# The third cross attention of a transformer kernel, reordered as a stream over heads

### Which function is being tuned?

```python
b, n, _ = x.shape                       # 8, 512
m = latents.shape[1]                    # 256
h, d = (NUM_HEADS, HEAD_DIM)            # 8, 64
scale = d ** (-0.5)
xn = layer_norm(x, gamma_x, beta_x)
ln = layer_norm(latents, gamma_l, beta_l)
q = (ln @ Wq).reshape(b, m, h, d)
kv_x = xn @ Wkv
k_x, v_x = (kv_x[..., :INNER], kv_x[..., INNER:])
kv_l = ln @ Wkv
...
k_x = rope_rotate_k(k_x)
...
k = jnp.concatenate([k_x, k_l], axis=2)     # 768 keys
v = jnp.concatenate([v_x, v_l], axis=2)
sim = jnp.einsum('bhid,bhjd->bhij', q, k)
attn = jax.nn.softmax(sim, axis=-1)
out = jnp.einsum('bhij,bhjd->bhid', attn, v)
out = jnp.transpose(out, (0, 2, 1, 3)).reshape(b, m, INNER)
return out @ Wo
```

### Which lines change?

The row-wise scores are now computed once, with both parts of the queries. The maximum is the bias of a row-wise exponential, which also gives the row sums. GpSimd divides the rows, TensorE transposes them (96 transposes a batch), and ScalarE copies them out of one PSUM bank. V becomes the stationary operand, with the 256 query columns moving; the two heads of a pair write the two halves of the partitions of one bank, so the result comes out transposed. Scores run two heads ahead, across batches. The copies of the high queries go from VectorE to GpSimd, those of the high keys from VectorE to ScalarE; the GpSimd copies of keys and the DMA go.

```diff
-        V2 = sb("l2_V", [P, 2, KB2, H2, HD2 + 1], at=l2)
+        V2 = sb("l2_V", [P, 2, KB2, H2, HD2], at=l2)
...
+        NP2 = 4
+        P2 = sb("l2_P", [P, NP2, QT, NK2], at=l2)
+        PT2 = sb("l2_PT", [P, NP2, KB2, SQ], at=l2)
+        nm2 = sb("l2_nm", [P, NP2, QT], at=l2)
+        sum2 = sb("l2_sum", [P, NP2, QT], at=l2)
+        rs2 = sb("l2_rs", [P, NP2, QT], at=l2)
...
+            def divide(b, h):
+                s = h % NP2
+                pool.wait_ge(S["l2_E"], b * TILES2 + QT * (h + 1))
+                pool.tensor_tensor(rs2[:, s, :], sum2[:, s, :], mone[:], ALU.pow).then_inc(S["l2_rs"], 1)
+                pool.wait_ge(S["l2_rs"], b * H2 + h + 1)
+                pool.nop(nofuse=True)
+                for j in range(QT):
+                    ins = pool.tensor_scalar(P2[:, s, j, :], P2[:, s, j, :], rs2[:, s, j:j + 1], None, ALU.mult)
+                ins.then_inc(S["l2_Pn"], 1)
...
+            def turn(b, u, prepare=True, norm=True):
+                for h in range(H2):
+                    if h == 0 and norm:
+                        first_norm(b + 3)
+                    if h == 2 and prepare:
+                        pool.wait_ge(S["l2_Pn"], b * H2 + h + AHEAD)
+                        copy_queries(b + 2, 1 - u)
+                    if h == H2 - 1 and norm:
+                        second_norm(b + 3)
+                    if prepare or h + AHEAD < H2:
+                        divide(b, h + AHEAD)
+
...
+            def rotate(turn, c):
+
+                done = NC2 * (turn - 1) + c + 1
+                if not (isinstance(turn, int) and turn == 1 and c < 2):
+                    dve.wait_ge(S["l2_K"], done - 2)
+                dve.wait_ge(S["l2_k"], done)
+                dve.tensor_tensor(ka[:, c % 2, :], bk(6), cosT[:], ALU.mult)
+                dve.tensor_tensor(kb[:, c % 2, :], bk(7), sinT[:], ALU.mult).then_inc(S["l2_kr"], 1)
+                dve.wait_ge(S["l2_kr"], done)
+                dve.tensor_tensor(ka[:, c % 2, :], ka[:, c % 2, :], kb[:, c % 2, :], ALU.add).then_inc(S["l2_ka"], 1)
...
+            def key_lows(turn, u, c):
+                dve.wait_ge(S["l2_khi"], NC2 * (turn - 1) + c + 1)
                 for r in range(2):
-                    dve.tensor_copy(QHH[HALF[1 - r], u, r::2, :], QHH[HALF[r], u, r::2, :])
-
-            def rotate(own, turn, u, chunks):
...
+            def maximum(b, h, j):
+
+                dve.wait_ge(S["l2_S"], b * TILES2 + QT * h + j + 1)
+                s = h % NP2
+                dve.tensor_reduce(nm2[:, s, j:j + 1], s_tile(j), AX.X, ALU.max, negate=True).then_inc(S["l2_max"], 1)
...
+            def turn(own, b, u, first=False, prepare=True, norm=True):
+                for h in range(H2):
+                    score = prepare or h + AHEAD < H2
+                    if h == 3 and not first:
+                        add(b - 1)
+                    if score:
+                        maximum(b, h + AHEAD, 0)
+                    if h == 0 and norm:
+                        moments(own, b + 2)
+                    if h == 1 and prepare:
+                        query_lows(b + 2, 1 - u)
+                    if h == 2 and prepare:
+                        latent_key_lows(b + 2, 1 - u)
+                    if 4 <= h and prepare:
+                        key_lows(b + 2, 1 - u, h - 4)
+                    if h == 7 and norm:
+                        first_norm(own, b + 2, b + 3)
+                    if score:
+                        maximum(b, h + AHEAD, 1)
+                    if 3 <= h < 7 and prepare:
+                        rotate(b + 2, h - 3)
+                    if h == 7 and norm:
+                        second_norm(b + 3)
 
             before = L0_OWN + (F0_OWN + L1_OWN) * (B // 2) + E1_OWN * (B // G1)
...
+            def key_highs(turn, u, c):
+                act.wait_ge(S["l2_ka"], NC2 * (turn - 1) + c + 1)
+                for r in range(2):
+                    ins = act.activation(KHL[HALF[r], u, 2 * c + r, 0:SK], ka[HALF[r], c % 2, :], ACT.Copy)
+                ins.then_inc(S["l2_khi"], 1)
...
+            def exponential(b, h, j):
+
+                act.wait_ge(S["l2_max"], b * TILES2 + QT * h + j + 1)
+                s = h % NP2
+                act.activation(P2[:, s, j, :], s_tile(j), ACT.Exp, bias=nm2[:, s, j:j + 1],
+                               accum_out=sum2[:, s, j:j + 1]).then_inc(S["l2_E"], 1)
+
+            def transposed(b, h, k, first=False):
+
+                if k == 0 and h % 2 == 0 and not (first and h < 4):
+                    act.wait_ge(S["l2_AV"], b * NC2 + h // 2 - 1)
+                n = h * (KB2 // 2) + k
+                act.wait_ge(S["l2_T"], b * GROUPS2 + n + 1)
+                act.activation(PT2[:, h % NP2, 2 * k:2 * k + 2, :], bk(0).rearrange("p (k q) -> p k q", q=SQ),
+                               ACT.Copy).then_inc(S["l2_PT"], 1)
+
+            def heads_out(b, c, first=False):
+
+                act.wait_ge(S["l2_AV"], b * NC2 + c + 1)
+                if c == 0 and not first:
+                    act.wait_ge(S["y"], 2 * B + b)
+                act.activation(O2T[:, c, :], bk(1)[:, 0:SQ], ACT.Copy).then_inc(S["l2_oT"], 1)
...
+            def turn(b, u, first=False, prepare=True):
+                for h in range(H2):
+                    score = prepare or h + AHEAD < H2
+                    if h < 4 and h % 2 == 0 and not first:
+                        heads_out(b - 1, 2 + h // 2)
+                    if h >= 4 and h % 2 == 0:
+                        heads_out(b, h // 2 - 2, first)
+                    if h == 1 and prepare:
+                        queries(b + 2, 1 - u)
+                    if h == 2 and prepare:
+                        latent_keys(b + 2, 1 - u)
+                    transposed(b, h, 0, first)
+                    if 4 <= h and prepare:
+                        key_highs(b + 2, 1 - u, h - 4)
+                    if score:
+                        exponential(b, h + AHEAD, 0)
+                    if h == 0 and prepare:
+                        tokens(b + 2)
+                    if h == 7 and prepare:
+                        values(b + 2, 1 - u, range(0, 2))
+                    transposed(b, h, 1)
+                    if score:
+                        exponential(b, h + AHEAD, 1)
+                    if h == 7 and prepare:
+                        values(b + 2, 1 - u, range(2, 4))
+                    transposed(b, h, 2)
                 if prepare:
...
-                def scores_t(h, k):
-
-                    n = h * (KB2 // 2) + k
-                    if n >= 2:
-                        pe.wait_ge(S["l2_P"], b * NU2 + n - 1)
-                    for a in range(2):
-                        t = 2 * k + a
-                        at, to = slice(t * P, (t + 1) * P), bk(n % 2)[:, a * SQ:(a + 1) * SQ]
-                        pe.matmul(to, KHL[:, u, h, at], QHH[:, u, h, :], start=True, stop=False)
...
+            def scores(b, u, h, j, first=False):
+
+                if j == 0 and h % 2 == 0:
+                    pe.wait_ge(S["l2_K"], NC2 * b + h // 2 + 1)
+                if j == 0 and h == 0:
+                    pe.wait_ge(S["l2_h"], 2 * b + 2)
+                if not (first and h == 0):
+                    pe.wait_ge(S["l2_E"], b * TILES2 + QT * h + j - 1)
+                s = s_tile(j)
+                for q, start in ((QHH, True), (QLM, False)):
+                    for cut in (slice(0, 512), slice(512, NK2)):
+                        ins = pe.matmul(s[:, cut], q[:, u, h, j * P:(j + 1) * P], KHL[:, u, h, cut], start=start, stop=not start)
+                ins.then_inc(S["l2_S"], 1)
+
+            def transposes(b, h, k, first=False):
+
+                n = h * (KB2 // 2) + k
+                if k == 0:
+                    pe.wait_ge(S["l2_Pn"], b * H2 + h + 1)
+                if not (first and n == 0):
+                    pe.wait_ge(S["l2_PT"], b * GROUPS2 + n)
+                for a in range(2):
                     for j in range(QT):
+                        ins = pe.transpose(bk(0)[:, a * SQ + j * P:a * SQ + (j + 1) * P],
+                                           P2[:, h % NP2, j, (2 * k + a) * P:(2 * k + a + 1) * P], ident[:])
+                ins.then_inc(S["l2_T"], 1)
+
+            def attend(b, u, c, t, first=False):
+
+                if t == 0:
+                    pe.wait_ge(S["l2_PT"], b * GROUPS2 + (c + 1) * KB2)
+                    if not (first and c == 0):
+                        pe.wait_ge(S["l2_oT"], b * NC2 + c)
+                    if c == 0:
+                        pe.wait_ge(S["l2_V"], KB2 * (b + 1))
+                for r in range(2):
+                    ins = pe.matmul(bk(1)[HALF[r], 0:SQ], V2[:, u, t, 2 * c + r, :], PT2[:, (2 * c + r) % NP2, t, :],
+                                    start=(t == 0), stop=(t == KB2 - 1))
+                if t == KB2 - 1:
+                    ins.then_inc(S["l2_AV"], 1)
...
+            def turn(b, u, first=False, prepare=True):
+                def ahead(h, j):
+                    if h + AHEAD < H2:
```

(179 more changed lines are left out.)

236 lines of the change are left out of this document (55 added, 181 removed).

### What does the profiler show before the change?

How to read it: one execution, slowest core, us unless ns; L and a number is a source line. 1 busy time by engine, 2 the same in 40 slices (tenths; PEclk the granted TensorE clock), 3 DMA queues, 4 the chain that set the end, 5 groups by cost and what they waited for, 6 DMA issues and landing times.

```text
span 1649.1 us, 23595 instructions
## 1 busy us (share of the span) xinstructions
PE 1261.1 (76%) x7703; PEld 826.1 (50%) x7707; DVE 1121.4 (68%) x2355; ACT 789.2 (48%) x1291; POOL 244.5 (15%) x237
## 2 busy tenths in 40 slices
PE   2578887885445379999997589979979999867670
PEld 1244454553224334444443247767668678746550
DVE  5887778763878766666666886867857866144557
ACT  1156655564222159999996123433433433334330
POOL 3611111100011200000001012101201011010630
PEclk9999999998557569999998779999999999977895
DMA  6000000000000023343331000000000000000200
GB/s 193 1 1 1 2 1 0 0 1 1 0 0 0 10 93 132 145 146 126 148 137 43 0 1 1 1 2 1 1 2 1 1 1 1 1 0 0 77 25 26
DMA packets 29250, 54.55 MB, mean 33 GB/s; under 512 B 3597, under 2 KB 21306, under 8 KB 25082
## 3 DMA queue, kind: packets, MB, share of 16 engines
q1 hardware_dynamic: 29178, 53.56, 9.5%
HBM read 52.21 MB, written 1.31 MB: 32 GB/s over the span
## 4 chain that ended last, share of the span: by engine, by line
PE 57%; DVE 21%; issue 11%; POOL 5%; ACT 4%; DVEq 0%; SPq 0%; DMA 0%; POOLq 0%; ACTq 0%
PE psum L1922 10%; PE psum L1461 7%; PE psum L1448 3%; PE psum L1450 3%; PE psum L1449 3%; DVE l_QA L544 3%; PE psum L1903 3%; PE psum L861 2%; PE psum L1904 2%; PE psum L1870 2%; POOL rstd L376 2%; PE psum L1883 2%; PE psum L1860 2%; PE psum L1859 2%; PE psum L1842 1%
## 5 line engine op out<-in xcount | busy, mean ns | idle before, releaser
L376 POOL TENSOR_TENSOR rstd<-ve,mhalf 128x2 f32<-128x2 f32 (+3 forms) x52 | 50.2, 965 | 1146.0 <-DVE ve L367 1146.0
L1807 ACT ACTIVATE l_PT<-psum 128x512 f32<-128x512 f32 x192 | 112.4, 596 | 190.1 <-PE psum L1904 189.6
L544 DVE TENSOR_REDUCE l_QA<-psum 128x1 f16<-128x512 f32 x256 | 167.4, 687 | 40.6 <-PE psum L787 40.1
L1922 PEld LDWEIGHTS psum<-l_V,l_PT 128*128 128x128 f32 x1536 | 182.4, 192 | 17.1 <-issue 10.0
L1922 PE MATMUL psum<-l_V,l_PT 128*128 128x65 f32 x1536 | 184.2, 271 | 0.0
L666 ACT ACTIVATE l_PT<-psum 128x1024 f32<-128x1024 f32 x128 | 130.8, 1029 | 65.2 <-PE psum L845 64.2
L1685 DVE TENSOR_REDUCE l_nm<-psum 128x1 f32<-128x768 f32 x128 | 118.4, 953 | 47.2 <-PE psum L1884 45.0
L1538 DVE SCALAR_TENSOR_TENSOR e_a<-e_v,e_cg 128x512 f32<-128x512 f32 x128 | 88.6, 693 | 85.5 <-ACT e_v L1504 85.4
L787 PE MATMUL psum<-l_KT,l_QT 128*128 128x512 f16 x256 | 100.9, 397 | 47.6 <-DVE l_QA L544 42.0
L1461 PE MATMUL psum<-e_a,e_wT 128*128 128x512 f32 x258 | 131.6, 592 | 0.0
L1903 PE MATMUL psum<-l_QHH,l_KHL 128*128 128x256 f16 x384 | 95.1, 277 | 17.6 <-ACT l_PT L1807 14.9
(11 more groups left out here) (389 smaller groups left out, 2486.7 us busy)
## 6 DMA issues: line engine op xcount, KB each, us to landing
e_C<-comb_rows SPq DMA_DIRECT2D x32, 1024.0 KB, 4.6
e_wn<-in_L_ffn_w SPq DMA_DIRECT2D x33, 128.0 KB, 2.1
l_m<-in_mask_Bx1xSxS_if SPq DMA_DIRECT2D x8, 512.0 KB, 3.3
e_wn<-in_L_ffn_w SPq DMA_DIRECT2D x33, 64.0 KB, 1.8
padb<-in_mask_BxS_ik SPq DMA_DIRECT2D x1, 1024.0 KB
out<-X SPq DMA_DIRECT2D x2, 512.0 KB, 3.2
X<-in_x SPq DMA_DIRECT2D x1, 896.0 KB, 11.3
Wkv<-in_L_xattn_Wkv SPq DMA_DIRECT2D x1, 512.0 KB
```

The lines of the kernel that those rows point to most:

```text
L544: dve.tensor_reduce(QA[:, u, n % QT, n // QT, NEGMAX:NEGMAX + 1], bk(4 + n % 2), AX.X, ALU.max, negate=True).then_inc(S["l0_max"], 1)
L1807: act.activation(PT2[:, h % 2, 2 * k:2 * k + 2, :], bk(n % 2).rearrange("p (k q) -> p k q", q=SQ), ACT.Exp).then_inc(S["l2_P"], 1)
L1922: ins = pe.matmul(bk(2 + c % 2)[:, at:at + HD2 + 1], PT2[:, h % 2, t, j * P:(j + 1) * P], V2[:, u, t, h, :], start=(t == 0), stop=(t == KB ...
```

### How fast was the old version?

| | |
|---|---|
| time, median of 3 runs | 1653.82 us (1652.92 to 1654.01) |
| profiled execution, its own time | 1650.85 us |
| its span | 1649.1 us |
| PE busy | 1261.1 us, 76% of the span |
| DVE busy | 1121.4 us, 68% |
| ACT busy | 789.2 us, 48% |
| POOL busy | 244.5 us, 15% |
| PE in the stage, 1023 to 1389 us | 52.1 to 57.0 us busy of each 61 us |
| DVE, ACT, POOL there | 40.6 to 46.0, 22.1 to 24.4, 7.2 to 9.1 us of each 61 us |

### Faster or slower?

Faster: a run takes 0.69% less time than it did.

| | before | after |
|---|---|---|
| median | 1653.91 us (6 runs) | 1643.65 us (6 runs) |
| ratio to before, 95% interval | | 0.9931 (0.9910 to 0.9951) |
| span of the profiled execution | 1649.1 us | 1641.4 us |
| the stage, from its first statistics to the end of the last output projection | 553.5 us | 545.1 us |
| of it, up to the first batch | 67.9 us | 56.8 us |

The kernel is 0.7% faster; the medians differ by 10.3 us. In the profiled executions the stage gives 8.4 us. Almost all of that was won before the first batch began (-11.1 us). The seven batches gained 2.1 us together, and the last one lost 4.8 us.

What follows compares the result with a forecast made beforehand. TensorE was taken to bound the stage. Work and barrier over seven batches (-21 us), the start before the first output (-22 us) and stalls on one bank (+28 us) sum to -15 us: 1638 us, range 1606 to 1668.

Steps and rivals of the forecast that it cites:

- The attention products gain nothing: Attention products on TensorE: 192 old matmuls take 23 us a batch, ninety-six new sets of two 21 to 24 us.
- The row-wise scores away: Scores on TensorE: the second, row-wise set of 16 tiles at 0.32 us goes, saving 5.1 us a batch.
- The 96 transposes of P: Added TensorE work in each batch: 96 transposes at about 0.12 us, 11.5 us.
- A batch also has a barrier: TensorE idles 3.23 us before transposing maxima and 2.66 us before slow queries in each batch; removing this gives back 8.4 us.
- The work was predicted to rise by 5.4 us a batch: TensorE's work in each batch, added transposes against removed scores and transposes of O: up 5.4 us.
- Before the first batch: Before the first output, 16 row maxima, a memset of keys and most of a norm leave the series: -22 us.
- The stall of 4 us a batch on the one bank of transposes: Transposes of P share one bank that ScalarE empties: 0.5 us of stall a head, +28 us in seven batches.
- The seven batches together: The looped batches: -21 us from work and barrier, +28 us from stalls on the transposes' bank.
- The forecast of slower: Exponentials wait for maxima behind VectorE's rotations, delaying ScalarE's copies: 1.2 us a head, 67 us, 1678 us; slower: chance 0.24.

### Why the kernel got faster by 10 us only

The main cause of the outcome: TensorE bounds the stage, the new order of the work takes nothing off it, and it waits nearly as long. Summed row by row, a batch of the kernel before has 55.7 us of TensorE work, one of the kernel after 56.0 us, and seven batches took 441.6 us where they had taken 443.7 us; that leaves for waits and slow clock 7.1 us a batch where it was 7.7 us (estimates, the mean length less the summed work). Even this small gain is not the stream's own. TensorE's loop in the kernel before jumps back twice in the stage, at some 7 us each time; with this loop written out and nothing else changed, the kernel before took 14.6 us less, as much as the whole rewrite gave within the intervals, and its seven batches 430.8 us. Against that the stream is slower by 10.8 us in seven batches.

The 8.4 us that the stage lost were won ahead of the first batch (56.8 us where it was 67.9 us), and the last batch gave 4.8 us back: it now carries the last two heads and the projection of the one before it, and with nothing to prepare it waits up to 1.27 us for GpSimd's divisions. What the stream pays and saves, each point tried on the chip:

- Two heads side by side is what paid. With both heads on the same half of the array, one after the other, the attention step takes 1.01 and not 0.58 us and the kernel 43.5 us more, slower than the kernel before (ratio 1.0194).
- Every single step between 128-column matmuls pays for two changes of width. A step costs 0.58 us where two in a row cost 1.02 us, and transposes ahead of it cost 0.53 and not 0.44 us. With the heads one after the other, 128 columns instead of 64 gave 27.8 us for as many matmuls. The price is 0.23 us for the way there and back, 5.5 us in a batch of 24 steps. The Trainium skill, TensorEngine Tiling (Array Packing), section Key Properties, says that changing the tiling mode drains the TensorE; the trace agrees in that time is lost at each change, and does not show what the engine does in it.
- VectorE normalises ahead of a row maximum that the stream waits for. With the maximum first, TensorE's 2.17 us wait at the end of a batch went, and so did the stretch at a granted clock of 0.68 behind it, between the levels of 1.2 and 2.4 GHz; the batch took 60.3 us instead of 63.5 us and the kernel 21.0 us less.
- GpSimd's 2.28 us divisions are waited for only in the last batch, but while they run VectorE's subtraction for the keys takes 0.95 and not 0.69 us, and its normalisation slows too (0.47 and not 0.34 us for a 128x128 block, the medians). Both stand ahead of the same maximum. With all but two of the 768 columns left undivided the kernel took 20.3 us less. This and the point before are not to be added, as both shorten one wait.

The prediction point by point. It said 1638 us, and 1643.65 us was measured; its steps were less exact than the sum. It counted from one output projection to the next. The stream runs that projection in the third head of the following batch, so its first one comes later in the stage (140.1 us in, where it was 127.2 us) and the seven distances are shorter (404.8 us, where they were 426.0 us); with the batches cut at their openings, as here, the two kernels compare like with like.

- "The attention products gain nothing" failed, and it was a miscount. The prediction took 96 sets of two matmuls a batch. There are 96 matmuls, that is 48 sets, in 24 steps. They took 13.9 us where the old ones took 20.7 us, a gain of 6.8 us a batch.
- The row-wise scores away (5.1 us predicted, 5.2 us found) was right. The 96 transposes of P (11.5 us predicted, 12.7 us found) were priced nearly right; at 0.44 us for four they would take 10.6 us, and the change of width adds 2.1 us.
- "A batch also has a barrier" that gives back 8.4 us each time failed. The rows that it was read from occur in two batches of the kernel before only, where TensorE jumps back in its loop. With TensorE's loop written out and every wait kept, the 3.23 and 2.66 us of idle went and the kernel before took 14.6 us less. Over the 6.7 us from the transposes of the maxima to the end of the queries the granted clock was 0.59, and the queries took 3.58 us from start to start where 1.83 us is usual. The Trainium skill, Runtime: NRT & Kernel Launch, section Instruction fetch mechanics, says that a taken branch to a target outside the current window stalls on a fetch; this case shows that the idle goes with the jump, not what is fetched. The changed kernel jumps back once in this stage, at 1145 us, and has no idle there; why stays open. The barrier itself, the wait for the maxima, costs 0.62 us a batch; a further 2.24 us ahead of the later scores are a wait for ScalarE, which first makes 4.1 us of copies for another batch.
- These two errors nearly cancel. The work was predicted to rise by 5.4 us a batch and rose by 0.3 us. Of the 8.4 us for the barrier, the jumps account for 2.1 us a batch (14.6 us over seven) and the maxima for 0.6 us. That the sum came so near is luck in this sense.
- Before the first batch, -22 us were predicted and -11.1 us found. This term was mis-sized by half. The stream's first batch still waits in series for queries, latent keys and four rotations, one after the other on TensorE, ScalarE and VectorE: TensorE sits idle 4.63 us before the latent keys and 4.63 us before the first keys.
- The stall of 4 us a batch on the one bank of transposes was in the main the wrong wait. In the batch that was summed the transposes start about 2.4 us late for their bank, 0.3 us a head; the larger part, 3.8 us, is the bank of the values and the slow clock behind it, which the prediction did not have, and 1.5 us are VectorE's subtractions for queries and latent keys. With two attention steps in a row the one bank did bind more: single waits of up to 1.2 us, 13.2 us in four batches, where the profile of the changed kernel lists 2.0 us in four. That order was still 9.1 us faster, for its fewer changes of width.
- The seven batches together were predicted 7 us longer and were 2.1 us shorter. The last batch was left out of the sum; it lost 4.8 us.

The forecast of slower, through VectorE's order delaying the exponentials and with them ScalarE's copies, was the right kind of mechanism, but in one head of eight, behind the normalisation and not the rotations, and at 2.2 us and not at 1.2 us in each.

### What carries over to other kernels?

Narrow matmuls side by side belong in runs, as every change between narrow and full stationary operands has a price (here 0.23 us on steps of 0.43 us). Count the matmuls of a new loop from its bounds before pricing them, and ask of an idle row in a looped kernel in which iterations it occurs before calling it a cost of each: here writing out one loop of the old kernel was worth as much as the rewrite. In a stream over several engines, look for the operation that others wait for and move bulk work behind it: here a swap of two lines was worth about twice the whole rewrite.

### What did the runs show of the hardware?

- Four matmuls of 256 float32 columns in two 64-column tiles took 0.43 us when the run was long (24 matmuls in 2.81 us at the end of the stage, the last one's latency of 0.2 us included), against 0.87 us for four of 128 columns one after the other.
- Idle of 2.1 to 2.2 us on TensorE at the end of a batch was followed in three of five batches by a stretch below full clock and in two not: after 2.17 us before 1207.18 us the scores ran at full speed, after the same 2.17 us before 1143.05 us at half. With the idle down to 1.29 us they ran at full speed.
- A GpSimd multiplication of 128x768 float32 by a value for each row took 2.28 us in the mean (2.20 to 2.74 us), 2.5 times ScalarE's 0.90 us for the exponential of the same shape. Beside it VectorE was slower in an operation with two SBUF inputs (up to 1.30 us, 0.69 us without) and in the normalisation of a 128x128 block (up to 0.81 us, 0.34 us without), and not in row maxima from PSUM (0.94 to 0.96 us throughout).
